# The first layer's feed-forward block, router, routing and experts as one program

## What was changed

`token_block` is deleted; `router`, `route` and `experts` stay for the second layer. One unrolled program, `feed_forward_and_experts`, takes their place in the first. Router and routing follow the feed-forward block by one to three sequences, on the same engines. Each expert has a region of 2048 rows in `xd` (it grows from 39 tiles to 128), so that a row's destination is its expert's base plus a running count, known as soon as its own sequence is ranked. The rows of the first five sequences give 12 early slots, all of them whole tiles; their table is made after those, and the table of the 27 late slots after the last sequence. There are 39 slots as before. What two buffers held (`aT`, `hT`, `z`) is one buffer each in the feed-forward part. Its weights are loaded during the attention pipeline, those of all eight experts (16.8 MB) during the feed-forward block. In the attention pipeline, the zero fills become 16 instead of 13, most of them 1280 KB, and the norm's tiles `zn` and `zg` go into two buffers of `z`.

```diff
+                if b == 4 and ff:
+                    load_feed_forward(sp, *ff)
...
-    xd0, yd0 = dram("xd0", (SLOTS0 * P, D)), dram("yd0", (SLOTS0 * P, D))
+    xd0, yd0 = dram("xd0", (NE * REGION, D)), dram("yd0", ((EARLY_SLOTS + LATE_SLOTS) * P, D))
...
-        token_block(nc, "ffn", c, X, Y, None, {...}, affine=True, gate=gate_x0, ffn=True)
-        router(nc, "router0", c, Y, a["L0_ffn_Wg"], a["L0_ffn_bg"], L)
-            route(nc, "route0", c, L, Y, 2, SLOTS0, xd0, dest, weight, slot_expert, gate_f0, ...)
-            experts(nc, "exp0", c, SLOTS0, xd0, yd0, slot_expert, em, a["L0_ffn_W1"], a["L0_ffn_W2"])
+                fills = [r[:, i:min(i + 10, r.shape[1]), :] for r in rows for i in range(0, r.shape[1], 10)]
+            feed_forward_and_experts(nc, "moe", c, ff, {...}, X, Y, L, xd0, yd0, dest, weight, gate_x0, gate_f0, ...)
...
+REGION = T
+EARLY_SEQUENCES, EARLY_SLOTS = 5, (5 * 2 * SEQ - (P - 1) * NE) // P
+LATE_SLOTS = (2 * T + (P - 1) * NE) // P - EARLY_SLOTS
...
+        # TensorE
+            turn(0)
+            for n in range(B):
+                up_bank(n, 0)
+                if n >= 2:
+                    logits(n - 2)
+                for j in range(1, HB):
+                    up_bank(n, j)
+                if n + 1 < B:
+                    turn(n + 1)
+                if n >= 2:
+                    rank(n - 2)
+                down(n)
+                if n >= 1:
+                    turn_router(n - 1)
+            turn_slot(0)
+            for s in range(SLOTS):
+                e = expert_of(s - 1) if s >= 1 else None
+                up_slot(s)
+                if s + 1 < SLOTS:
+                    turn_slot(s + 1)
+                # s == 0: logits(B - 2), 1: rank(B - 2), 2: turn_router(B - 1), 3: logits(B - 1), 4: rank(B - 1)
...
+                if s >= 1:
+                    down_slot(s - 1, e)
...
+        # ScalarE, for each sequence n
+                if n >= 2:
+                    bring_router(n - 2)
+                hidden(n, 0)
+                if n >= 1:
+                    norm_root(nc, act, t1, step1, root1, n - 1)
+                for j in range(1, HB):
+                    hidden(n, j)
+                if n + 1 < B:
+                    bring(n + 1)
+                if n >= 1:
+                    norm_root(nc, act, t2, step2, root2, n - 1)
...
+        # GpSimd
+            for n in range(1, B + 1):
+                if n >= 3:
+                    scatter(n - 3)
+                gain_and_shift(n - 1)
+                if n < B:
+                    add_bias(n)
...
+            scatter(B - 2)
+            scatter(B - 1)
...
+        # VectorE
+            def destinations(n):
+                dve.wait_ge(k_ready, n + 1)
...
+                then(nc.vector.tensor_tensor(rt["pos"][:, :, :], bankK[:, 0:NU * NE].rearrange("p (u e) -> p u e", u=NU),
+                                             rt["carry"][:, :].unsqueeze(1).broadcast_to([P, NU, NE]), ALU.add))
+                nc.vector.tensor_tensor(rt["carry"][:, :], bankK[:, 2 * NE:3 * NE], rt["carry"][:, :], ALU.add).then_inc(k_out, 1)
...
+            for n in range(1, B):
+                rows(n - 1)
+                if n >= 2:
+                    top_experts(n - 2)
+                new_rows(n - 1)
+                if n >= 2:
+                    destinations(n - 2)
+                if n - 2 == EARLY_SEQUENCES - 1:
+                    early_table()
+            dve.wait_ge(b_loaded, 32)
+            expert_matrix(0)
+            rows(B - 1)
+            for s in range(SLOTS):
+                if s + 1 == EARLY_SLOTS:
+                    dve.wait_ge(late_made, 1)
+                if s + 1 < SLOTS:
+                    expert_matrix(s + 1)
+                if s == 0:
+                    top_experts(B - 2)
+                    new_rows(B - 1)
+                if s >= 1:
+                    slot_rows(s - 1)
+                # s == 1: destinations(B - 2), 3: top_experts(B - 1), 4: destinations(B - 1) and late_table(),
+                # 6: centre(), 9: weights(), 11: pack_destinations(), which turns region rows into rows of yd
```

More of the change, by code:

```diff
@@ L332, in load_context, with attention_pipeline @@
     sp.dma_start(mem["C"][:, :, :], mem["ctx_in"].rearrange("b (u p) d -> p (b u) d", p=P)).then_inc(mem["c_in"], 16)
-def attention_pipeline(nc, tag, c, mem, X, Y, cross, masks=None, gate=None, fills=(), keys_out=None):
+def attention_pipeline(nc, tag, c, mem, X, Y, cross, masks=None, gate=None, fills=(), keys_out=None, ff=None):
     rope, layers = mem["rope"], len(mem["layers"])
@@ L361, in attention_pipeline @@
         AO = sb("AO", [P, 2, NU, D])
-        z = sb("z", [P, NU, D])
+        z = sb("z", [P, 2, NU, D])
         t = root_tiles(sb)
@@ L366, in attention_pipeline @@
         if affine:
-            ybb, zn, zg = sb("ybb", [P, NU, D]), sb("zn", [P, NU, D]), sb("zg", [P, NU, D])
+            ybb = sb("ybb", [P, NU, D])
             t0 = root_tiles(lambda n, s, d=F32: sb("x" + n, s, d))
@@ L735, in gain_and_shift @@
                 pool.wait_ge(normed, m + 1)
-                nc.gpsimd.tensor_tensor(zg[:, :, :], zn[:, :, :], rows_of(w_of(m)["gain"]), ALU.mult).then_inc(gained, 1)
+                nc.gpsimd.tensor_tensor(z[:, m % 2, :, :], z[:, m % 2, :, :], rows_of(w_of(m)["gain"]), ALU.mult).then_inc(gained, 1)
                 pool.wait_ge(gained, m + 1)
-                nc.gpsimd.tensor_tensor(here(Y, m), zg[:, :, :], rows_of(w_of(m)["shift"]), ALU.add).then_inc(y_done, 1)
+                nc.gpsimd.tensor_tensor(here(Y, m), z[:, m % 2, :, :], rows_of(w_of(m)["shift"]), ALU.add).then_inc(y_done, 1)
             nc.gpsimd.memset(V[:, :, :, :], 1.0).then_inc(ready0, 1)
@@ L877, in row_stats @@
                     dve.wait_ge(x_new, m + 1)
-                row_moments(nc, dve, z if affine else here(X, m), t, moments, m)
+                row_moments(nc, dve, z[:, m % 2] if affine else here(X, m), t, moments, m)
             def norm(m):
                 dve.wait_ge(rooted, m + 1)
-                if affine and m:
-                    dve.wait_ge(gained, m)
-                normal_rows(nc, z if affine else here(X, m), zn if affine else here(Y, m), t).then_inc(normed, 1)
+                normal_rows(nc, z[:, m % 2] if affine else here(X, m), z[:, m % 2] if affine else here(Y, m), t).then_inc(normed, 1)
                 dve.wait_ge(normed, m + 1)
@@ L929, in by_sequence @@
     body(B - 1, 1, B // 2 - 1, False, False)
[L932 to L1038, removed]
-                    pe.wait_ge(h_out, NF // 2 * n + j + 1)
-                    for f in (2 * j, 2 * j + 1):
-                        for kc in range(NC):
-                            ins = nc.tensor.matmul(bankH[j][:, (f % 2) * SEQ:(f % 2 + 1) * SEQ],
-                                                   w1[:, kc, f * P:(f + 1) * P], aT[:, p, kc, :],
-                                                   start=(kc == 0), stop=(kc == NC - 1))
-                    ins.then_inc(h_ready, 1)
-            def down(n, p):
-                pe.wait_ge(h_out, NF // 2 * (n + 2))
-                pe.wait_ge(z_done, n + 1)
-                for u in range(NU):
-                    for f in range(NF):
-                        ins = nc.tensor.matmul(bankZ[p][:, u * D:(u + 1) * D], hT[:, p, f, u * P:(u + 1) * P],
-                                               w2[:, f, :], start=(f == 0), stop=(f == NF - 1))
-                ins.then_inc(z_ready, 1)
-            def first():
-                turn(0, 0, 0)
-                turn(1, 1, 0)
-                pe.wait_ge(w_loaded, n_w)
-                if ffn:
-                    up(0, 0)
-            def body(n, p, k, more, more2):
-                if not ffn:
-                    project(n, p)
-                else:
-                    if more:
-                        up(n + 1, 1 - p)
-                    down(n, p)
-                if more2:
-                    turn(n + 2, p, k + 1)
-            by_sequence(pe, first, body)
-        @block.scalar
-        def _(act):
-            def bring(n, p):
-                act.wait_ge(turned, n + 1)
-                act.wait_ge(z_ready, n + 1)
-                nc.scalar.activation(flat(aT[:, p, :, :]), bankT[p][:, :], ACT.Copy).then_inc(t_out, 1)
-            def hidden(n, p):
-                act.wait_ge(z_ready, n + 1)
-                for j in range(NF // 2):
-                    act.wait_ge(h_ready, NF // 2 * n + j + 1)
-                    for f in (2 * j, 2 * j + 1):
-                        ins = nc.scalar.activation(hT[:, p, f, :], bankH[j][:, (f % 2) * SEQ:(f % 2 + 1) * SEQ],
-                                                   ACT.Relu, bias=b1[:, f:f + 1])
-                    ins.then_inc(h_out, 1)
-            def first():
-                act.sem_inc(t_out, 2)
-                act.sem_inc(z_ready, 2)
-                if ffn:
-                    act.sem_inc(h_out, NF // 2)
-                bring(0, 0)
-                bring(1, 1)
-                if ffn:
-                    act.wait_ge(w_loaded, n_w)
```

(173 more changed lines are left out.)

392 lines of the change are left out of this document (387 added, 5 removed).

## The computation

```python
# end of L0_xattn: x4 are the rows after the second attention and its norm
x5 = relu(x4 @ ff_w1 + ff_b1) @ ff_w2 + ff_b2            # 256 -> 1024 -> 256
x  = x + tanh(g_xattn[0]) * layer_norm(x4 + x5, ln3_g, ln3_b)

# L0_ffn on y = _layernorm(x): 8 experts, each row goes to its best two
logits = y @ Wg + bg
w, idx = top_k(softmax(logits), 2);  w = w / sum(w)
for e in range(8):
    h = relu(y @ W1[e] + b1[e])                          # 256 -> 1024
    out += combine[:, e:e+1] * (h @ W2[e] + b2[e])       # 1024 -> 256
x = x + tanh(g_ffn[0]) * out
# ... then the second layer: attention on the context, top-1 experts
```

## Baseline

| | |
|---|---|
| median of 3 runs | 1586.51 us |
| profiled execution | 1586.55 us, span 1584.8 us |
| TensorE busy over the span | 1226.3 us (77%) |
| VectorE busy | 704.8 us (44%) |
| ScalarE busy | 571.1 us (36%) |
| GpSimd busy | 429.6 us (27%) |
| DMA | 156.72 MB, mean 99 GB/s |
| zero fills of `xd` before the scatter | 11 of 640 KB and 2 smaller, issued from 96.7 to 397.6 us |

### Its profile

One profiled execution on the slowest core, in us unless ns is written; L12 is line 12 of the kernel. 1 busy time (PEld: TensorE's weight loads), 2 busy tenths in 40 slices (PEclk: granted clock), 3 DMA queues, 4 the chain that ended last, 5 costly groups with the idle time before them and its releaser, 6 DMA issues. The chain is left out here.

```text
span 1584.8 us, 28158 instructions
## 1 busy us (share of the span) xinstructions
PE 1226.3 (77%) x8504; PEld 992.2 (63%) x8505; DVE 704.8 (44%) x2526; ACT 571.1 (36%) x1358; POOL 429.6 (27%) x750
## 2 busy tenths in 40 slices
PE   3699999999866995509999999225888786199992
PEld 2466666666535884509999999214665555189991
DVE  3588666767730454302222222374877651112222
ACT  1266565656542331103333333101555461033330
POOL 2344444434341212161000000444332220420003
PEclk9799999999997997559999999656999995599996
DMA  8665464645202010327511110625534302473103
GB/s 216 132 138 135 113 128 102 127 113 121 60 2 83 27 40 34 140 95 240 196 33 40 33 40 30 184 49 120 113 81 99 74 2 87 166 240 141 36 33 113
DMA packets 115222, 156.72 MB, mean 99 GB/s; under 512 B 15780, under 2 KB 95148, under 8 KB 110252
## 3 DMA queue, kind: packets, MB, share of 16 engines
q1 hardware_dynamic: 102904, 113.62, 28.6%
q0 software_dynamic: 12224, 41.95, 8.0%
HBM read 103.23 MB, written 43.52 MB: 93 GB/s over the span
## 5 line engine op out<-in xcount | busy, mean ns | idle before, releaser
L1565 ACT ACTIVATE exp_hT<-exp_H,em_b 128x128 f32<-128x128 f32 x496 | 141.8, 368 | 295.4 <-PE exp_H L1520 295.4
L1520 PEld LDWEIGHTS exp_H<-exp_xT,exp_w1s 128*128 128x128 f32 x1984 | 238.8, 197 | 12.4 <-issue 5.9
L1520 PE MATMUL exp_H<-exp_xT,exp_w1s 128*128 128x128 f32 x1984 | 239.8, 281 | 7.8 <-DVE exp_w1s L1592 5.8
L1532 PE MATMUL exp_Y<-em_W,exp_hT 128*128 x992 | 224.6, 379 | 1.6 <-DVE exp_ys L1599 1.6
L818 DVE CUSTOM_DVE_ANT_0 att_masked_scores<-att_S,Bm 128x256 bf16<-128x256 f32 x512 | 191.5, 419 | 57.5 <-PE att_S L516 44.5
L1532 PEld LDWEIGHTS exp_Y<-em_W,exp_hT 128*128 128x128 f32 x992 | 183.6, 190 | 24.8 <-issue 2.4
L660 ACT ACTIVATE att_PT<-att_T 128x512 f32<-128x512 f32 x256 | 151.6, 595 | 83.1 <-PE att_T L536 74.0
L1599 DVE TENSOR_TENSOR exp_ys<-exp_Y,em_b 128x256 f32<-128x256 f32 x62 | 26.3, 424 | 298.0 <-PE exp_Y L1532 298.0
L1636 POOL DMA_INDIRECT comb_g<-yd,dest x48 | 45.9, 957 | 376.6 <-PEq L1620 359.1
L1592 DVE COPY exp_w1s<-em_W 128x2048 f32 x62 | 76.4, 1233 | 136.2 <-issue 105.5
L516 PE MATMUL att_S<-L_KS,L_QS 96*128 96x256 bf16 x512 | 99.1, 275 | 18.5 <-DMA L_KS<-att_k_dram 9.6
(11 more groups left out here) (327 smaller groups left out, 1993.1 us busy)
## 6 DMA issues: line engine op xcount, KB each, us to landing
em_W<-in_L_ffn_W POOLq DMA_DIRECT2D x28, 1024.0 KB, 7.5
exp_xs<-xd SPq DMA_DIRECT2D x62, 128.0 KB, 2.0
yd<-exp_ys SPq DMA_DIRECT2D x62, 128.0 KB, 1.7
xd<-zero SPq DMA_DIRECT2D x11, 640.0 KB
att_q_dram<-att_pq SPq DMA_DIRECT2D x16, 384.0 KB, 3.9
att_k_dram<-att_pk SPq DMA_DIRECT2D x16, 384.0 KB, 2.8
L_QS<-att_q_dram SPq DMA_DIRECT2D x16, 384.0 KB, 4.6
L_KS<-att_k_dram SPq DMA_DIRECT2D x16, 384.0 KB, 7.6
```

What stands on the lines that cost most here:

```text
L1520: ins = nc.tensor.matmul(bankH[half][:, f * P:(f + 1) * P], w1s[:, p, cc, g * P:(g + 1) * P], xT[:, p, cc * P:(cc + 1) * P], start=(cc == ...
L1532: ins = nc.tensor.matmul(bankY[:, 0:D], hT[:, p, f * P:(f + 1) * P], w2e[:, f, :], start=(f == 0), stop=(f == NF - 1))
L1565: ins = nc.scalar.activation(hT[:, p, g * P:(g + 1) * P], bankH[half][:, f * P:(f + 1) * P], ACT.Relu, bias=b1[:, bass.ds(e * NF + g, 1)])
```

## A guess before measuring

Bound by TensorE in the feed-forward block and slots, and by a chain of small stages between; gains of 83, 7.9 and 7 us (98), less 10 and 3, net 85, giving 1501 us, range 1484 to 1524.

## Timing with the edit

Run time went down by 4.7%.

The kernel after takes 1511.01 us, the median of 4 runs between 1507.82 and 1519.59 us; the kernel before takes 1586.08 us. The ratio is 0.9534, with a 95% interval of 0.9507 to 0.9561: faster by 75 us. The profiled execution took 1511.45 us, its span is 1509.7 us.

The account below looks back on a forecast made before the run.

Parts of the forecast that it names:

- the closed hole: Between feed-forward block and first slot: a 98 us hole closes, less router's 11 us and ranking's 4 us, so 83 us go.
- The start: Before the first feed-forward matmul: loading the feed-forward weights early removes its wait of 7.9 us.
- the larger zero fills: In the attention part: larger fills share the queues with attention's loads and give back about 3 us.
- 10 us of stalls: First slots: VectorE's norms, search and late table between matrix copies, and ScalarE waiting for roots, give back 10 us.
- the warm start: The 39 slots: no start at the low clock, 282 us at 7.2 us a slot against 289, so 7 us gained.
- The way to a slower kernel: Feed-forward sequences: stages line up, some 30 us in place of 16.5, costing 108 us, ending at 1610; chance of slower 0.03.

## Looking back

### Why the prediction was right, and where it was off

**The gain is the closed hole.** Before, 97.8 us passed between the last matmul of the feed-forward block and the first slot; now 0.3 us pass. From the first feed-forward matmul to the first slot it takes 139.3 us in place of 219.7 us, and these 80.4 us are more than the whole gain of 75.1 us in the spans. The forecast for this step was 83 us: the hole of 98 us, less 15 us for the router's and the ranking's matmuls. The mechanism held, but the number came so close because errors cancelled. The matmuls of router and ranking took only 8.7 us there (seven turns of 0.44 us, six times the logits at 0.81 us, six rankings of 0.14 us), and 4.5 us of TensorE's waits for ScalarE's copy of the turned rows, which the forecast did not count, are gone. Against these 11 us stand 13 us for a wait that the forecast put at nothing, the ranking's, told below.

**Most of it comes from routing on the way, not from starting early.** With all slots held back until the last sequence was routed and scattered, the kernel took 1538.67 us, 45 us less than the kernel before, which took 1583.67 us beside it, and only a hole of 30 us came back. The other 28 us are what the early slots, and so the regions for each expert, give directly. The regions are also what lets a row be scattered before the counts of all experts are known, so this split is one of the slots' start, not of the regions' whole worth; a kernel that routes on the way into a packed list wasn't run.

**The start gave somewhat more than forecast.** Loading the feed-forward weights during the attention was put at 7.9 us, less 3 us for the larger zero fills. The first matmul came 8.5 us earlier. The fills cost nothing that shows: in the attention's 440 us the DMA share went from 0.47 to 0.57 and the rate from 105 to 137 GB/s, and the block behind it began no later. Over six executions with this code the first matmul began between 482.5 and 485.6 us, so the 3.6 us above the forecast are hardly more than this spread. Busy time of that stretch in the kernel after:

```profile
40.00:480.00 440.00, 386.03 (x3050) 269.06 (x3104) 296.19 (x1468) 235.97 (x448) 189.47 (x417) 0.97 0.57 137
```

**The slots were the step that failed.** I expected 39 slots at the steady rate of 7.2 us each, starting warm, 282 us, plus 10 us of stalls. They took 308.3 us, longer than the 289.4 us of before, which began at the low clock. The steady slot takes 7.65 us. The main reason is that the rows of a slot now have one tile where they had two, while the order of SyncE's queue stayed: the load of the next rows stands behind the store of an earlier result and is issued 1.09 us after it. With two tiles it came 8.7 us ahead of the turn of its rows; with one it comes 2.1 us ahead, and lands as TensorE already wants them. With the store put one slot later, and still one tile, the slots came every 7.25 us and the stage took 295.6 us, 12.7 us less. I had carried the rate of the two-tile slots over and taken the load as hidden, without laying its place in the queue beside the turn. That two tiles would do as well in the kernel after is argued from the kernel before and was not run. The Trainium skill, DMA: Bandwidth & Descriptors, section Anatomy of one DMA — SWDGE (gpsimd) path, says in passing that a DMA engine waits on no semaphore: the wait is on the issuing sequencer, before dispatch. That section is on DMAs issued from GpSimd and these are issued from SyncE, but the timeline agrees, as the load's issue follows the store's in every steady slot shown, though its own condition, that the tile's last rows are turned, was met some 5 us before.

The second error in the slots is the warm start. It was put at 7 us, the 289 us of before less 39 steady slots. But only the first slot shows the low clock (0.50 from 712 to 718 us): it took 7.65 us before and takes 4.63 us now, 3.0 us less. The stalls were sized about right: with the store one slot later the stage took 295.6 us, 9 us more than the 289.4 us of before less these 3.0 us.

**The ranking's wait was put at nothing.** TensorE stood 11.4 us before the ranking, in six sequences, and the matmuls behind the longest of these waits took another 1.6 us at the low clock (a granted clock of 0.52 for 3 us). The forecast set 14 us of VectorE work for a sequence against 16.5 us of matmuls and took the two as free of each other. A sequence took 17.5 us. Moving the ranking's matmuls 3.5 us later, between the halves of the block's second matmul, took 10.9 us off the stretch, and 3.8 came back in the slots. The root is that VectorE's search runs beside GpSimd's gain, shift and bias: three operations of 0.17 us took 1.06, 0.92 and 1.19 us, 2.65 us more a sequence where TensorE waited 1.5. With these GpSimd operations cut to 8 columns all three took 0.17 us, and the wait fell from 11.4 to 0.3 us. This agrees with the Trainium skill, SBUF — State Buffer, section Who interferes with whom, by which a VectorE instruction with two inputs in SBUF (the on-chip memory that these tiles lie in) contends with a GpSimd instruction that reads SBUF.

**The sum, and what was luck.** By stretch, in us gained:

| stretch | forecast | measured |
|---|---|---|
| up to the first feed-forward matmul | 7.9 - 3 | 8.5 |
| from there to the first slot | 83 | 80.4 |
| the 39 slots | 7 - 10 | -18.9 |
| the rest | 0 | 5.1 |
| total | 85 | 75.1 |

Two costs that the forecast had at nothing were 13.0 us (the ranking) and 12.7 us (the load behind the store), and the warm start gave 4 us less. Of these 30 us, some 20 were made up by things that it did not foresee either: 11 us in the stretch to the first slot, 3.6 us at the start and 5.1 us in the rest. That the forecast of 1501 us lay only 10 us off is in part luck. The rest's 5.1 us are no effect of the change that could be shown: over six kernels with the same code there it took between 576.1 and 582.8 us. With the store one slot later and the ranking 3.5 us later, both costs were taken out, and the kernel took 1489.03 us.

**The way to a slower kernel was not taken.** It had a sequence at 30 us with matmuls, norms, gain and search one behind the other. They overlapped: a sequence took 17.5 us, and TensorE was busy for 127.50 of 139 us.

### What to carry to other kernels

When stages are merged to close a hole, price the hole first, as it is the sure part, and then lay every small step of each in-order queue beside the engine that waits for it; two busy sums that fit side by side don't show that they will. A wait of a few tenths of a microsecond that repeats in every iteration, with its releaser issued right behind an unrelated store, is a ring through the queue and may be worth a reordering by one step: here that was 12.7 us. Where two buffers become one, the load into it is issued one step nearer to its use, and a queue order that did no harm before can then be felt. Small VectorE operations of two SBUF inputs that feed the critical engine should not be placed beside GpSimd's long ones.

### What was not expected of the hardware

An operation of VectorE on 16 columns grew from 0.17 to as much as 1.20 us beside a GpSimd operation of 1.27 us and ended with it. Of the search's operations it struck those with two tiles in SBUF as inputs that began after the GpSimd operation; one that began 0.01 us ahead of it took 0.18 us, and the reductions with one input that ran beside GpSimd took their 0.17 us. TensorE's waits of some 2.4 to 3.9 us in a busy stretch could be followed by matmuls at the low clock. After 3.93 us, in the kernel after, 32 matmuls took 8.73 us in place of 7.15. In the slots of the three kernels with the store one slot later, the ranking later, or both, waits of 2.35 to 2.85 us were followed by 32 matmuls of 5.29 to 6.78 us in place of 3.73, so a wait of 2.43 us cost 3.05 us more than it shows. In the kernel after, a wait of 2.41 us had no such sequel (3.84 us), nor had one of 2.35 us with the small GpSimd operations (3.84 us), and the runs don't tell what decides it.
